# An adaptive expert mix and a per-head FFN in fp32: tiles ordered by batch quarter, with quarter gathers

## What was changed

The tiles run quarter by quarter: all 8 chunks of the first 512 tokens, then all of the second, and so on. x is handed over as two arrays, the first quarter and the other three; 8 gathers of 2 KB rows bring the first quarter, and 8 gathers of 6 KB rows, one behind each of the first 8 scatters, bring the rest. `up` and `down` are loaded in four pieces of 1, 1, 2 and 4 chunks. TensorE multiplies a tile of ones from the front on, and more often between the small products. The attention is normalized through a scaled identity in the attention product. The bias of the first quarter is made by two products on column tiles (64 of 128 output rows each) and copied by ScalarE to `mix_b`; the expert weights of the first quarter are mixed first, those of the other three together behind the first tile's `up`. The first two transposed tiles are taken by ScalarE. The last two tiles run `down` on column tiles of 128 rows, with one addition instead of two, and the last tile goes out in one scatter. The core of the diff:

```diff
+        LOADS = [(0, 1), (1, 2), (2, 4), (4, CHUNKS)]
+        REST = (QT - 1) * PAIRS * 16
+
+        def trans_bank(r):
+
+            return HB + 2 if r == 1 else ZB
...
+            load_up(0)
+            sp.wait_ge(s_gathered[0], 16)
+            load_dn(0)
+            sp.wait_ge(s_gathered[2], 16)
+            load_up(1)
+            load_dn(1)
+            sp.wait_ge(s_gathered[CHUNKS - 1], 16)
+            load_up(2)
+            load_dn(2)
...
+            for q in range(1, QT):
                 sp.dma_start(mix_b[:, q * TW:(q + 1) * TW],
                              bias_dram[q * TW:(q + 1) * TW].rearrange("(a n) -> a n", a=1).broadcast_to((P, TW))
                              ).then_inc(s_mixb[q], 16)
-            sp.dma_start(up_w[:, 1:CHUNKS, :], up_rows[:, 1:CHUNKS, :]).then_inc(s_up_rest, 16)
-            sp.dma_start(dn_sb[:, 1:CHUNKS, :], dn_rows[:, 1:CHUNKS, :]).then_inc(s_dn_rest, 16)
-            sp.wait_ge(s_scattered, (TILES + 1) * 16)
+            load_up(3)
+            load_dn(3)
...
-                pool.indirect_dma_start(out=g[:, c, :, :].rearrange("p q n -> p (q n)"), out_offset=None, in_=xt,
+                pool.indirect_dma_start(out=g[:, c, 0, :], out_offset=None, in_=xt_first,
                                         in_offset=bass.IndirectOffsetOnAxis(ap=perm_sb[:, c:c + 1], axis=0),
                                         ).then_inc(s_gathered[c], 16)
 
+            def gather_rest(c):
+
+                pool.indirect_dma_start(out=g[:, c, 1:QT, :].rearrange("p q n -> p (q n)"), out_offset=None,
+                                        in_=xt_rest,
+                                        in_offset=bass.IndirectOffsetOnAxis(ap=perm_sb[:, c:c + 1], axis=0),
+                                        ).then_inc(s_gathered_rest[c], 16)
...
-                c, q = r // QT, r % QT
-                pool.wait_ge(s_final, 2 * (r + 1))
+                q, c = r // CHUNKS, r % CHUNKS
+                if r < TILES - 2:
+                    pool.wait_ge(s_final, 2 * (r + 1))
+                else:
+                    pool.wait_ge(s_final_col, 1 if r == TILES - 2 else 3)
                 pool.indirect_dma_start(out=out,
                                         out_offset=bass.IndirectOffsetOnAxis(ap=idx[:, c, q:q + 1], axis=0),
                                         in_=g[:, c, q, :], in_offset=None).then_inc(s_scattered, 16)
 
             pool.wait_ge(s_perm, 16)
-            gather(0)
-            gather(1)
+            for c in range(CHUNKS):
+                gather(c)
             pool.wait_ge(s_idx, QT)
-            for r in range(TILES - 1):
+            for r in range(TILES):
                 scatter(r)
-                if r % QT == 0 and r // QT + 2 < CHUNKS:
-                    gather(r // QT + 2)
-            out_halves = out.rearrange("r (h n) -> (r h) n", h=2)
-            pool.wait_ge(s_idx_last, 2)
-            for h in range(2):
-                pool.wait_ge(s_final_last, h + 1)
-                pool.indirect_dma_start(out=out_halves,
-                                        out_offset=bass.IndirectOffsetOnAxis(ap=idx_last[:, h:h + 1], axis=0),
-                                        in_=g[:, CHUNKS - 1, QT - 1, h * HW:(h + 1) * HW],
-                                        in_offset=None).then_inc(s_scattered, 16)
+                if r < CHUNKS:
+                    gather_rest(r)
...
+            nc.scalar.activation(expd[:, :, :], logits[:, :].rearrange("p (k a) -> p k a", a=1).broadcast_to((B, K, 16)),
+                                 ACT.Exp, bias=neg_top[:, :], accum_out=total[:, :]).then_inc(s_cact, 1)
             nc.scalar.activation(warm[:, :], neg_top[:, :], ACT.Gelu)
 
-            act.wait_ge(s_aggb, 1)
-            nc.scalar.activation(mix_b_row[:, :], ps[0:B, YB, 0:CH], ACT.Copy).then_inc(s_bias_row, 1)
-
-            for part in range(3):
-                lo, hi = PARTS[part]
-                act.wait_ge(s_aggw, part + 1)
-                nc.scalar.activation(mix_w[:, lo:hi, :].rearrange("p a (n o) -> p n a o", n=OB),
-                                     aggregated(part, slice(0, P)), ACT.Copy).then_inc(s_mixw, 1)
+            act.wait_ge(s_trans, 1)
+            nc.scalar.activation(xp[:, 0, :, :], ps[:, ZB:ZB + 2, 0:HALF], ACT.Copy).then_inc(s_xp, 1)
+            act.wait_ge(s_aggw, 1)
+            nc.scalar.activation(mix_w[:, 0:PAIRS, :].rearrange("p a (n o) -> p n a o", n=OB),
+                                 aggregated_first(slice(0, P)), ACT.Copy).then_inc(s_mixw, 1)
+            act.wait_ge(s_biased, 1)
+            nc.scalar.activation(mix_b[:, 0:TW], ps[:, YB + 1, :], ACT.Copy).then_inc(s_mixb[0], 1)
+            act.wait_ge(s_trans, 2)
+            nc.scalar.activation(xp[:, 1, :, :], ps[:, HB + 2:HB + 4, 0:HALF], ACT.Copy).then_inc(s_xp, 1)
+
+            def take_rest():
+
+                act.wait_ge(s_aggb, 1)
+                nc.scalar.activation(mix_b_row[:, :], ps[0:B, YB, 2 * REST:2 * REST + CH], ACT.Copy).then_inc(s_bias_row, 1)
+                for bank in range(2):
+                    act.wait_ge(s_aggw, 2 + bank)
+                    nc.scalar.activation(
+                        mix_w[:, PAIRS:QT * PAIRS, bank * 32:(bank + 1) * 32].rearrange("p a (n o) -> p n a o", n=2),
+                        aggregated_rest(slice(0, P), bank), ACT.Copy).then_inc(s_mixw, 1)
...
+                if r == 0:
+                    take_rest()
...
+            nc.vector.tensor_scalar(scale[:, :], cond[0:B, C_ID:C_ID + B], inv_total[:, :], 16.0,
+                                    ALU.mult, ALU.mult).then_inc(s_cdve, 1)
...
+            def final_col(r, bank, lo, hi, n):
+
+                rows = g[:, r % CHUNKS, r // CHUNKS, lo:hi]
+                dve.wait_ge(s_down_col, n)
+                nc.vector.tensor_tensor(rows, ps[:, bank, 0:hi - lo], rows, ALU.add).then_inc(s_final_col, 1)
+
+            select(0, BQ)
+            expert_biases()
+            select(BQ, B)
             nc.vector.tensor_copy(att_t[:, :], ps[:, HB, 192:192 + B]).then_inc(s_att_t, 1)
-            select(0)
...
+            final_col(TILES - 2, YB, 0, TW, 1)
+            final_col(TILES - 1, ZB, 0, HW, 2)
+            final_col(TILES - 1, ZB + 1, HW, TW, 3)
...
+            pe.wait_ge(s_ones, 1)
+            warm_up(7)
...
+            def aggregate_rest():
+
+                pe.wait_ge(s_sel, 2)
+                pe.wait_ge(s_mixw, 1)
+                pe.wait_ge(s_att_t, 1)
+                nc.tensor.matmul(ps[0:B, YB, 2 * REST:2 * REST + CH], att_t[:, :], cond[:, C_BK:C_BK + CH],
+                                 start=True, stop=True).then_inc(s_aggb, 1)
+                pe.wait_ge(s_bias_row, 1)
+                pe.wait_ge(s_mixb[0], 1)
+                for n in range(OB):
+                    for odd in range(2):
+                        last = nc.tensor.matmul(
+                            aggregated_rest(half(odd), n // 2)[:, n % 2, :, :], cond[:, C_WK + n * CH:C_WK + (n + 1) * CH],
+                            att_sel[:, BQ:B, :].rearrange("p (a h) o -> p a h o", h=2)[:, :, odd, :],
+                            start=True, stop=True)
+                    if n % 2:
+                        last.then_inc(s_aggw, 1)
+
+            def bias_first():
+
+                pe.wait_ge(s_terms, 1)
+                for j in range(2):
+                    last = nc.tensor.matmul(ps[half(j), YB + 1, :], ones[:, half(j)],
+                                            bias_terms[:, :, :].rearrange("p b o -> p (b o)"), start=True, stop=True)
+                last.then_inc(s_biased, 1)
...
+                bank = trans_bank(r)
+                if r >= 2:
...
-                if early:
-                    pe.wait_ge(s_ones, 1)
-                    pe.wait_ge(s_terms, 1)
-                    pe.wait_ge(s_xp, 1)
-                    for i in range(2):
-                        nc.tensor.matmul(ps[:, ZB + i, HALF:2 * HALF], ones[:, :],
-                                         bias_terms[:, :, :].rearrange("p (a h) o -> p h a o", h=2)[:, i, :, :],
-                                         start=True, stop=False)
+                q = r // CHUNKS
...
+            def down_col(r, bank, lo, hi):
+
+                pe.wait_ge(s_gelu, (r + 1) * MC)
+                for n in range(MC):
+                    for e in range(HEADS):
+                        last = nc.tensor.matmul(ps[half(e), bank, 0:hi - lo], dn[:, r % CHUNKS, e, n, :],
+                                                hid[:, r % 2, n, e, lo:hi], start=(n == 0), stop=(n == MC - 1))
+                last.then_inc(s_down_col, 1)
+
             pe.wait_ge(s_cdve, 4)
-            nc.tensor.matmul(ps[:, HB, 192:192 + B], att_rep[:, :, :].rearrange("p k a -> p (k a)"),
-                             cond[0:B, C_ID:C_ID + B], start=True, stop=True).then_inc(s_cmm, 1)
+            nc.tensor.matmul(ps[:, HB, 192:192 + B], expd[:, :, :].rearrange("p k a -> p (k a)"), scale[:, :],
+                             start=True, stop=True).then_inc(s_cmm, 1)
```

(208 more changed lines are left out.)

3 lines of the change are left out of this document (removed).

## The computation

```python
# 1. per batch: softmax attention over 8 experts, a 64x64 weight and a bias
h = gelu(embedding @ W0 + b0); h = gelu(h @ W1 + b1)
att = softmax(h @ W2 + b2)                              # (32, 8)
agg_w = einsum('bk,koi->boi', att, weight)              # (32, 64, 64)
agg_b = att @ bias_k                                    # (32, 64)
y = einsum('boi,bih->boh', agg_w, x) + agg_b[:, :, None]
# 2. read as 4 x 512 tokens of 1024 features: permute features, 16 heads of 64
t = y.reshape(4, 512, 1024).reshape(2048, 1024)[:, perm].reshape(2048, 16, 64)
t = gelu(einsum('bhd,hdm->bhm', t, up))                 # m = 256
t = einsum('bhm,hmd->bhd', t, down).reshape(2048, 1024)
out = x + t[:, unperm].reshape(32, 64, 1024)
```

## Baseline

| what | value |
|---|---|
| time, median of 3 runs | 166.95 us (166.94 to 167.53) |
| the profiled execution's own time | 168.9 us |
| its span in the profile | 167.1 us |
| TensorE matmul busy | 152.0 us (91%) |
| VectorE busy | 85.2 us (51%) |
| ScalarE busy | 68.6 us (41%) |
| GpSimd busy | 40.3 us (24%) |
| mean granted TensorE clock | 0.988 |

### Profiler output for the unedited kernel

One profiled execution on the slowest core, in us unless ns is written; L12 is line 12 of the kernel. 1 busy time (PEld: TensorE's weight loads), 2 busy tenths in 40 slices (PEclk: granted clock), 3 DMA queues, 4 the chain that ended last, 5 costly groups with the idle time before them and its releaser, 6 DMA issues.

```text
span 167.1 us, 6850 instructions
## 1 busy us (share of the span) xinstructions
PE 152.0 (91%) x3146; PEld 78.4 (47%) x3146; DVE 85.2 (51%) x144; ACT 68.6 (41%) x76; POOL 40.3 (24%) x46
## 2 busy tenths in 40 slices
PE   3839789999999999999999999999999999999930
PEld 3627644554445455454544445454545544453310
DVE  1212424555566665555666665555555555664430
ACT  3801154444444444444444444444444444444400
POOL 3200000422233222411141224222422222222251
PEclk9999999999999999999999999999999999999995
DMA  5952891183118211731155114711281111111321
GB/s 121 298 237 75 245 342 45 56 267 125 59 49 270 82 60 63 235 151 67 63 151 233 63 67 104 278 65 67 79 301 67 67 65 62 52 49 44 123 78 47
DMA packets 7068, 20.77 MB, mean 124 GB/s; under 512 B 1024, under 2 KB 3456, under 8 KB 6016
## 3 DMA queue, kind: packets, MB, share of 16 engines
q0 software_dynamic: 3728, 16.78, 28.1%
q1 hardware_dynamic: 3168, 3.55, 7.0%
q10 hardware_dynamic: 144, 0.00, 0.0%
HBM read 11.93 MB, written 8.40 MB: 122 GB/s over the span
## 4 chain that ended last, share of the span: by engine, by line
PE 87%; DMA 6%; DVE 2%; issue 1%; POOLq 1%; POOL 1%
PE ps L404 33%; PE ps L438 32%; PE ps L383 9%; PE ps L355 9%; DMA g<-xt,perm_sb 5%; DMA perm_sb<-perm 1%; PE ps L336 1%; PE ps L371 1%; DVE g L285 1%; DVE xp L247 1%; POOLq L46 1%; POOL out L169 1%; DVE t L264 0%; PE ps L447 0%; POOL out L153 0%
## 5 line engine op out<-in xcount | busy, mean ns | idle before, releaser
L201 ACT ACTIVATE hid<-ps 128x1024 f32<-128x1024 f32 x64 | 62.0, 1021 | 74.2 <-PE ps L404 74.2
L404 PE MATMUL ps<-t,up_w 64*64 64x512 f32 x512 | 60.8, 590 | 0.0
L438 PE MATMUL ps<-hid,dn 64*64 64x512 f32 x496 | 59.0, 591 | 0.0
L153 POOL DMA_INDIRECT out<-g,idx x31 | 30.0, 966 | 117.8 <-DVE g L285 117.8
L285 DVE TENSOR_TENSOR g<-ps,g 128x512 f32<-128x512 f32 x62 | 42.5, 686 | 28.6 <-PE ps L438 28.5
L247 DVE COPY xp<-ps 128x512 f32<-128x512 f32 x32 | 22.1, 692 | 35.1 <-PE ps L355 35.1
L355 PEld LDWEIGHTS ps<-cond,g 64*64 64x64 f32 x1024 | 21.2, 137 | 20.4 <-issue 10.5
L383 PEld LDWEIGHTS ps<-mix_w,xp 64*64 64x64 f32 x1024 | 21.0, 137 | 18.6 <-DVE xp L247 9.4
L404 PEld LDWEIGHTS ps<-t,up_w 64*64 64x64 f32 x512 | 16.7, 134 | 18.4 <-issue 18.4
L438 PEld LDWEIGHTS ps<-hid,dn 64*64 64x64 f32 x496 | 16.1, 134 | 18.5 <-issue 16.6
L355 PE MATMUL ps<-cond,g 64*64 64x64 f32 x1024 | 21.1, 221 | 3.5 <-DMA g<-xt,perm_sb 3.3
(11 more groups left out here) (37 smaller groups left out, 19.8 us busy)
## 6 DMA issues: line engine op xcount, KB each, us to landing
mix_b<-bias_dram SPq DMA_DIRECT2D x4, 256.0 KB, 4.9
up_w<-up_l SPq DMA_DIRECT2D x1, 896.0 KB, 9.3
dn<-down_l SPq DMA_DIRECT2D x1, 896.0 KB, 11.3
out<-g,idx POOLq DMA_INDIRECT x31, 2.8
cond<-packed SPq DMA_DIRECT2D x1, 176.5 KB, 2.8
cond<-packed SPq DMA_DIRECT2D x1, 128.0 KB, 2.7
up_w<-up_l SPq DMA_DIRECT2D x1, 128.0 KB, 3.1
dn<-down_l SPq DMA_DIRECT2D x1, 128.0 KB, 3.0
```

Of the source, the lines that this page charges most:

```text
L153: pool.indirect_dma_start(out=out, out_offset=bass.IndirectOffsetOnAxis(ap=idx[:, c, q:q + 1], axis=0), in_=g[:, c, q, :], in_offset=None) ...
L201: nc.scalar.activation(hid[:, r % 2, c, :, :], ps[:, HB + 2 * c:HB + 2 * c + 2, :], ACT.Gelu).then_inc(s_gelu, 1)
L404: last = nc.tensor.matmul(ps[half(j), HB + 2 * n + e, :], up_w[half(e), c, n * P + j * DH:n * P + (j + 1) * DH], t[half(e), r % 2, :], sta ...
L438: last = nc.tensor.matmul(ps[half(e), YB + i, :], dn[half(i), c, e, n, :], hid[half(i), r % 2, n, e, :], start=(n == 0), stop=(n == MC - 1))
```

## A guess before measuring

TensorE was taken to bound the middle, busy throughout 40 to 80 us, leaving gains only at the front and tail. 166.95 less 5.9 (front) and 1.8 (tail) gave about 159.3 us, 8 times in 10 between 157.2 and 162.3.

## On the chip

The kernel needs nearly the same time, 0.33% more.

The changed kernel takes 168.0 us (median of 20 runs, 167.21 to 168.14), the kernel before 167.39 us (median of 20, 166.67 to 169.73). The ratio is 1.0033, with a 95% interval of 1.0017 to 1.0049: a little slower, by less than half a per cent.

What follows compares the result with a forecast made beforehand.

Steps and rivals of the forecast that it cites:

- I expect the transposition right behind the attention product.: Front: with quarter gathers bringing a quarter of the bytes, the first transposition follows the attention product, 3.3 us sooner than 11.19.
- The attention product ends at 7.85 us: Front: end of the attention product read from the trace of before, with the first transposition starting only at 11.19 us.
- The forecast's doubt: Front: if earlier TensorE work does not raise its speed, 1.5 to 2 us of the 5.9 us gain are lost.
- The chain from there to the second `up`: Front: summed steps from the transposition through mix, small products and aggregation put the second tile's up at about 18.5 us.
- bias products: Front, behind the first transposition: four of 2.08 us become two on column tiles, about 1 us if TensorE is at speed.
- The base: Starting points of the sum: second up at 24.41 us in the trace, and 166.95 us as the time of before.
- the 5.9 us claimed for the front: Front: the second tile's up starts at about 18.5 us instead of 24.41, a gain of 5.9 us.
- The tail: End: one addition fewer and one last scatter start the last scatter at about 160.7 instead of 162.50 us, 1.8 us sooner.
- The loads in the new order: First eight tiles: last weight load 10 us late stalls TensorE, about 169 us; strongest counter-case, slower by over 0.5% given 0.03.
- the 7.7 us forecast: Whole kernel: the claimed gains of 5.9 us in the front and 1.8 us in the tail together.

## Looking back

### Why the prediction was wrong

The forecast was 159.3 us, 5% below before; measured were 168.0 against 167.39 us. The main cause is the filler products: the change raised them from 6 to 23 and put them into TensorE's queue ahead of the serial chain of small products, and so moved the last of these, the attention product, from 7.21 to 12.25 us. With the old fillers put back alone the changed kernel took 163.73 us, a ratio to before of 0.9786 instead of 1.0033; with no fillers at all it took 163.62 us. The new fillers alone made the old kernel slower, 170.75 us, ratio 1.023.

Point by point:

- **"I expect the transposition right behind the attention product."** Right: it is so in every trace of the changed kernel, and the quarter gather never holds it. **"The attention product ends at 7.85 us"**, read from the kernel before, was carried over to the changed kernel, and this is the step that failed. The forecast treated the fillers as work that might raise TensorE's speed or not, and gave them no duration. One filler takes about 0.45 us (4.53 us for ten), and TensorE ran its matmuls in the order of the program: seven of them hold the first small product until 4.04 us (2.76 with the old fillers), and ten stand between the third one and the attention product, whose operand was ready at 9.32. With the old fillers that operand is ready at 7.31: the first thirteen fillers, in place of three, cost 2.0 us, and the last ten 2.9.
- **Speed.** The forecast's doubt, 1.5 to 2 us lost if the fillers do not raise the speed, was on the right side but looked at the wrong cost. They do not: the transposition at 12.81 us still took 1.13 us, with TensorE busy since 0.99. But from there to the second tile's `up` it is 11.55 us (to 24.36) where the forecast had about 10.65 (7.85 to 18.5): 0.9 us, against 5 us for the late start. From the start of the first transposition to the first later group of 32 instructions at full pace it was 6.8 us in the changed kernel (12.81 to 19.63), 4.6 us with the old fillers put back (7.92 to 12.54) and 3.5 us with no fillers at all (7.77 to 11.26). Two traces of the kernel before differ by 1.9 us in this (6.3 and 4.4 us), so one trace of each does not show that fillers put the rise off; nor did they bring it forward to the first transposition in any trace. The Trainium skill ("TensorE: Matmul & The Clock Gate", section "What's actually happening") states that the slow clock is the default state and that activity releases it. The traces agree in that every front begins slow and ends fast, but these 46 filler instructions, 10.8 us of matmuls ahead of 12.25 us, did not release it.
- **The chain from there to the second `up`.** The forecast added up the steps and gave about 18.5 us; without the new fillers the start is at 19.30 (old fillers) or 18.54 us (none). That 18.54 fits so well is in part luck: the transposition, the first aggregation and the bias products took 3.49 us there (7.77 to 11.26) where the terms give about 2.4, and the steps behind them 7.28 us where they leave about 8.25. One term was also misread: the row of four "bias products" before is two products of two instructions each. The change has as many, so they were not halved, and they took 1.92 us in the changed kernel, at the lower speed, where about 1 us was forecast for full speed.
- **The base.** The gain was counted from 24.41 us, in the trace of an execution of 168.9 us, but taken off a median of 166.95 us. In a second trace of the kernel before, of an execution of 166.87 us, the same instruction starts at 22.39, 2.02 us sooner, of which 1.61 are a shorter wait for the gather (to 9.58 instead of 11.19). So of the 5.9 us claimed for the front 2.0 were not there to be had in an execution of about the time that the sum began with; 3.1 us were (22.39 - 19.30), once the fillers are as before. That second execution is 0.5 us below the median of 20 runs, so a typical one has a little more to give.
- **The tail.** The last scatter was to start 1.8 us sooner, as the tail got shorter. From the second `up` to the last scatter's start it takes 136.36 us in the changed kernel and 138.08 in that second trace of the kernel before: 1.72 us. But a scatter of a whole tile at the end has more behind it than one of a half: from its start to the end of the span are 5.18 us against 4.63, and 0.55 us are given back.
- **The loads in the new order**, by which the forecast saw 169 us if TensorE had to wait for the last weights, did no harm in the changed kernel: from the second `up` at 24.36 to 40 us TensorE is busy for all 15.64 us, and between 40 and 80 us for all 40.00, as before.

The spans add up: 24.36 - 22.39 = 1.97 us later at the second `up`, 1.72 less to the last scatter, 0.55 more behind it, together 0.80 us, and the spans are 165.9 and 165.1. With the old fillers it is -3.09, -1.35 and +0.54, together -3.9 us, and the spans are 161.2 and 165.1. So even with the old fillers 3.8 of the 7.7 us forecast are missing: 2.0 by the base, 0.8 in the chain, 0.45 on the way to the last scatter and 0.54 behind it.

What stays open: with the front 5 to 6 us earlier, a new stall of 0.3 us (old fillers) or 0.8 us (none) appears between 33 and 37 us, which the profile puts down to no wait, while the DMA engines are busy for 0.85 and 0.90 of the time from 30 to 40 us. They are busy for 0.81 there in the changed kernel with its own fillers too, where no stall appears (0.47 and 0.53 in the two traces of the kernel before), so busy DMA engines alone do not explain it. Its cause wasn't tried. It eats most of what the kernel without fillers gains in front over the one with the old ones (18.54 against 19.30 us at the second `up`, but 155.82 against 156.03 at the last scatter).

### What to carry to other kernels

Filler products are part of the queue of an engine that works it off in order, as TensorE did its matmuls here: give each a duration from a row of the same shape, and lay them out between the moments at which the serial chain's operands come; those that run past such a moment are on the path, whatever they were put in for. Before a wait is counted as a gain, see that the traced execution is a typical one: its own time was 1.5 us above the median here, and the wait that the change was to remove was 1.6 us longer than in a second trace; and take a gain off the time of the execution that it was read from. A summed chain can come out within a microsecond, in part by errors that cancel, while the forecast fails at the point that the chain was hung from.

### What the runs showed of the hardware

A filler's price is that of loading its weights far more than that of its columns: three of 128x128 by 64 columns took 1.52 us in the changed kernel (from 4.43 us on), three by 128 columns 1.65 us with the old fillers put back (from 5.39 us on), and for the ten fillers that took 4.53 us, weight loads (331 ns each on average) were under way for 4.34 us. All of these ran at the lower speed. So narrowing fillers made them hardly cheaper.

The granted clock in the profile's windows reads 1.00 over the whole front, also where the same 32 instructions take 1.13 us that take 0.64 to 0.69 later. Here the level was read from durations: in the slow stretch a matmul instruction of 512 columns took 1061 ns (the bias products of the changed kernel), later 589 ns, 1.8 times less, which is read as the lower of the two levels, 1.2 GHz, and then 2.4 GHz. In every trace TensorE rose to the upper one during the bias products of the front or within 2 us behind them; what raised it was not isolated.
